# Counting the last eight edge groups in sixteen half steps in a graph-network kernel

## The diff under test

The number of groups is kept, but the last eight steps of counting (a group of four tiles each) become sixteen steps of two tiles: the eight first halves, in the same order by block, and then the eight second halves. The two needs of a first half are worked out on their own (half_lead, half_key, need[:, 2:4]); a second half waits for the needs of its group. VectorE, ScalarE and TensorE run the sixteen steps unrolled instead of in a loop, and each of them ends with an addition to CT.

```diff
@@ -36,11 +36,14 @@
 FILL = 2
 NTR = 2 * (FILL + E // HE + NB)
 CUT = NDBL // 2
-NSTEP = NDBL + NB
+NUNIT = NDBL + NB
+LATE = NUNIT - NB
+NSTEP = NUNIT + NB
 CODED = NDBL + 2 * NB
-HS_AT, BLK_AT, NEED_AT = 0, NSTEP, 2 * NSTEP
+HS_AT, BLK_AT, NEED_AT = 0, NUNIT, 2 * NUNIT
 COMP_NEED_AT = NEED_AT + 2 * NDBL
-ORDER_W = COMP_NEED_AT + 4 * NB
+HALF_NEED_AT = COMP_NEED_AT + 4 * NB
+ORDER_W = HALF_NEED_AT + 2 * NB
 COMP_PLACES = (11, 28, 45, 62)
 RW = 2 + H
 EPS = 1e-5
@@ -157,7 +160,7 @@
         pair_diag = ctf[0:NB, 5416:5424]
         both = ctf[:, 5424:5432]
         pick = ctf[:, 6144:8192].rearrange("p (b t) -> p b t", b=NB)
-        group_cum = ctf[:, 3584:3840]
+        group_cum, half_cum = ctf[:, 3584:3840], ctf[:, 3840:4096]
         rec_src = PV[:, :].rearrange("p (t r) -> p t r", r=RW)
         kvst = PR[:, :].rearrange("p (s w) -> p s w", s=2)
         kvst_v = kvst[:, :, C:KVW].rearrange("p s (h e) -> p s h e", e=DV)
@@ -221,6 +224,10 @@
                 return s * GT, GT
             if s < CUT + NB:
                 return CUT * GT + (s - CUT) * 2, 2
+            if s >= NUNIT:
+                return (s - NB - NB + NCOMP) * GT + 2, 2
+            if s >= LATE:
+                return (s - NB + NCOMP) * GT, 2
             return (s - NB + NCOMP) * GT, GT
 
         places = list(range(CUT)) + list(range(CUT + NCOMP, NG))
@@ -412,20 +419,23 @@
 
             for k in range(NSTEP):
                 t0, n = step_tiles(k)
-                half = sp.value_load(order_i[0:1, HS_AT + k:HS_AT + k + 1], min_val=0, max_val=(NTR - n) // 2)
-                if n == GT:
-                    k2 = k if k < CUT else k - NB
-                    where = [NEED_AT + a * NDBL + k2 for a in range(2)]
+                u = k if k < NUNIT else k - NB
+                half = sp.value_load(order_i[0:1, HS_AT + u:HS_AT + u + 1], min_val=0, max_val=(NTR - GT) // 2 + (CUT <= k < CUT + NB))
+                if CUT <= k < CUT + NB:
+                    where = [ORDER_W + a for a in range(2)]
+                elif LATE <= k < NUNIT:
+                    where = [HALF_NEED_AT + a * NB + k - LATE for a in range(2)]
                 else:
-                    where = [ORDER_W + a for a in range(2)]
-                if n == GT or k == CUT:
+                    where = [NEED_AT + a * NDBL + (u if u < CUT else u - NB) for a in range(2)]
+                if not CUT < k < CUT + NB:
                     need = [sp.value_load(order_i[0:1, w:w + 1], min_val=16 * 8, max_val=16 * EPP // 2) for w in where]
                     for a in range(2):
                         sp.wait_ge(scattered[a], need[a])
+                source = half * 2 + (2 if k >= NUNIT else 0)
                 if k >= 2:
                     sp.wait_ge(group_in[k % 2], 16 * (k // 2))
                 sp.dma_start(recs[:, t0:t0 + n, :],
-                             records.rearrange("(t p) r -> p t r", p=P)[:, bass.ds(half * 2, n), :]).then_inc(group_in[k % 2], 16)
+                             records.rearrange("(t p) r -> p t r", p=P)[:, bass.ds(source, n), :]).then_inc(group_in[k % 2], 16)
 
             sp.wait_ge(codes_made, 1)
             for i, (lo, hi) in enumerate(code_parts):
@@ -453,7 +463,7 @@
             sp.dma_start(W[:, 8:16, :].rearrange("p (k a) c -> p k (a c)", k=KC),
                          W1.rearrange("(k p) c -> p k c", p=P)).then_inc(ld_w1, 16)
             w2v = W2.rearrange("(k p) c -> p k c", p=P)
-            sp.wait_ge(agg_done, NSTEP)
+            sp.wait_ge(agg_done, NUNIT)
             sp.dma_start(W[:, 0:4, :], w2v[:, 0:4, :]).then_inc(ld_w2a, 16)
             sp.wait_ge(tile_full, first["z2T0"])
             sp.dma_start(W[:, 4:8, :], w2v[:, 4:8, :]).then_inc(ld_w2b, 16)
@@ -663,9 +673,11 @@
                     count_sources(g + a, a, (g + a) * GT)
             for g in range(CUT, CUT + NB):
                 count_sources(g, g % 2, *step_tiles(g))
-            with act.Fori(CUT + NB, NSTEP, 2) as g:
+            with act.Fori(CUT + NB, LATE, 2) as g:
                 for a in range(2):
                     count_sources(g + a, a, (g + (a - NB + NCOMP)) * GT)
+            for g in range(LATE, NSTEP):
+                count_sources(g, g % 2, *step_tiles(g))
 
 
             def exps(g):
@@ -831,7 +843,8 @@
             link(vec.tensor_copy(pad_i[:, :], tot8))
             link(vec.scalar_tensor_tensor(half8, end8, float(FILL), tot8, ALU.add, ALU.subtract))
             lead, key = small[:, 8, 0:1], small[:, 9, 0:1]
-            need = small[:, 10, 0:2]
+            need = small[:, 10, 0:4]
+            half_lead, half_key = small[:, 30, 0:1], small[:, 30, 1:2]
             lone8, pair8, pend8, pbeg8, lend8, lex8, edge8 = (small[:, 11 + i, :] for i in range(7))
             mine, lone_mine = small[:, 18, :], small[:, 19, :]
             facts, mine_facts = small[:, 20:24, :], small[:, 24:28, :]
@@ -859,17 +872,23 @@
             vec.tensor_copy(mineT, ps[0:NB, 2, 0:P]).then_inc(mineT_made, 1)
             link(vec.tensor_tensor(lead, half_p, begin_p, ALU.subtract))
             link(vec.scalar_tensor_tensor(lead, lead, float(HE), width_p, ALU.mult, ALU.add))
+            link(vec.tensor_scalar(half_lead, lead, -float(HE), None, ALU.add))
             dve.wait_ge(group_cum_ps, 1)
-            link(vec.tensor_scalar(group_cum, ps[:, 3, 0:EPP], lead, None, ALU.is_lt))
+            vec.tensor_scalar(group_cum, ps[:, 3, 0:EPP], lead, None, ALU.is_lt)
+            link(vec.tensor_scalar(half_cum, ps[:, 3, 0:EPP], half_lead, None, ALU.is_lt))
             dve.sem_inc(index_read, 1)
-            link(vec.tensor_reduce(key, group_cum, AX.X, ALU.add))
+            vec.tensor_reduce(key, group_cum, AX.X, ALU.add)
+            link(vec.tensor_reduce(half_key, half_cum, AX.X, ALU.add))
+            vec.tensor_tensor(half_key, half_key, filled, ALU.mult)
             link(vec.tensor_tensor(key, key, filled, ALU.mult))
-            vec.tensor_scalar(need[:, 0:1], key, 16.0, float(EPP + 15), ALU.add, ALU.min)
-            link(vec.tensor_scalar(need[:, 1:2], key, 8.0, float(EPP + 7), ALU.add, ALU.min))
-            vec.tensor_scalar(pad_i[:, 0:2], need, 16.0, None, ALU.max)
+            for i, k in enumerate((key, half_key)):
+                vec.tensor_scalar(need[:, 2 * i:2 * i + 1], k, 16.0, float(EPP + 15), ALU.add, ALU.min)
+                last = vec.tensor_scalar(need[:, 2 * i + 1:2 * i + 2], k, 8.0, float(EPP + 7), ALU.add, ALU.min)
+            link(last)
+            vec.tensor_scalar(pad_i[:, 0:4], need, 16.0, None, ALU.max)
             link(vec.scalar_tensor_tensor(key, key, float(P), iota_p[:, :], ALU.mult, ALU.add))
-            link(vec.tensor_scalar(pad_i[:, 0:2], pad_i[:, 0:2], 4, None, ALU.arith_shift_right))
-            link(vec.tensor_copy(need, pad_i[:, 0:2]))
+            link(vec.tensor_scalar(pad_i[:, 0:4], pad_i[:, 0:4], 4, None, ALU.arith_shift_right))
+            link(vec.tensor_copy(need, pad_i[:, 0:4]))
             link(vec.tensor_scalar(need, need, float(16 * 8), None, ALU.mult))
             vec.tensor_scalar(ranks[:, :], ident[:, 0:NDBL], key, None, ALU.mult).then_inc(keys_made, 1)
             roots = [0]
@@ -951,7 +970,7 @@
                 link(vec.memset(CT[:, b, :], 0.0))
             n = first["order"]
             dve.wait_ge(tile_full, n + 1)
-            vec.tensor_reduce(order_i[:, ORDER_W:ORDER_W + 2], ps[0:1, n % NBANK, COMP_NEED_AT:ORDER_W].rearrange(
+            vec.tensor_reduce(order_i[:, ORDER_W:ORDER_W + 2], ps[0:1, n % NBANK, COMP_NEED_AT:HALF_NEED_AT].rearrange(
                 "o (a h) -> o a h", a=2), AX.X, ALU.max)
             vec.tensor_copy(order_i[:, 0:ORDER_W], ps[0:1, n % NBANK, 0:ORDER_W]).then_inc(dve_drained, 1)
 
@@ -986,8 +1005,8 @@
                     last = vec.tensor_scalar(ohd[a][:, j, :], iota_c[:, :], tiles[:, j, 1:2], None, ALU.is_equal)
                 last.then_inc(count_dst_made, 1)
 
-            def count_flush(g, a, wait=True):
-                at = dve.value_load(order_i[0:1, bass.ds(g + BLK_AT, 1)], min_val=0, max_val=NB - 1)
+            def count_flush(g, a, wait=True, at=None):
+                at = dve.value_load(order_i[0:1, bass.ds((g if at is None else at) + BLK_AT, 1)], min_val=0, max_val=NB - 1)
                 dve.wait_ge(counts_ps, g + 1)
                 if wait:
                     dve.wait_ge(counts_added, g)
@@ -1004,11 +1023,14 @@
             for g in range(CUT, CUT + NB):
                 count_onehots(g, g % 2, *step_tiles(g))
                 count_flush(g - 1, 1 - g % 2)
-            with dve.Fori(CUT + NB - 1, NSTEP - 1, 2) as g:
+            with dve.Fori(CUT + NB - 1, LATE - 1, 2) as g:
                 for a in range(2):
                     count_onehots(g + (a + 1), a, (g + (a + 1 - NB + NCOMP)) * GT)
                     count_flush(g + a, 1 - a)
-            count_flush(NSTEP - 1, 1)
+            for g in range(LATE, NSTEP):
+                count_onehots(g, g % 2, *step_tiles(g))
```

(14 more changed lines are left out.)

## What the kernel has to compute

```python
src = jax.random.randint(_gk2, (32768,), 0, 1024)
dst = jax.random.randint(_gk3, (32768,), 0, 1024)     # sorted by dst, src permuted with it
# layer 0, row = src, col = dst, 8 heads of 64
scores = einsum('ehd,ehd->eh', q[row], k[col]) * scale + bias
p = exp(scores - segment_max(scores, row)[row])
alpha = p / segment_sum(p, row)[row]
x = x + segment_sum(alpha[:, :, None] * v[col], row).reshape(L, C) @ Wo + bo
x = x + silu(ln(x) @ W1 + b1) @ W2 + b2
# layers 1 to 3: mean over the edges that end in a node
agg = segment_sum(x[src], dst) / max(deg, 1)
h = x @ w_self.T + agg @ w_neigh.T + bias             # then a norm, and relu in layers 1 and 2
```

## Baseline

| | us |
|---|---|
| median of 3 runs | 1426.24 (1422.45 to 1430.64) |
| the profiled execution | 1430.77 |
| its span in the profile | 1428.8 |

### One profiled run, no edit

The page is one execution under the profiler, slowest core; times in us unless marked ns, Lnnn a source line. Parts: engine busy times, 40 slices in busy tenths (PEclk is TensorE's granted clock), DMA queues, the critical chain, the costliest instruction groups (busy, mean ns, idle before and its releaser), DMA issues.

```text
span 1428.8 us, 19158 instructions
## 1 busy us (share of the span) xinstructions
PE 1246.0 (87%) x4768; PEld 679.2 (48%) x4768; DVE 1002.4 (70%) x1649; ACT 694.9 (49%) x2322; POOL 653.7 (46%) x717
## 2 busy tenths in 40 slices
PE   3599666665587999999999999799999999998997
PEld 2445222221232666776776776444444444443443
DVE  7525799996789999999999999577220154124067
ACT  2204466664464999999999999522100100110010
POOL 5777777777042788888888887000000000000030
PEclk7799799998788999999999999999999999999999
DMA  9813011111032899999999999700101002000001
GB/s 324 252 64 108 7 13 13 10 8 8 7 134 71 302 341 336 348 334 345 343 352 333 358 341 328 259 30 0 59 12 48 0 0 74 0 0 0 0 15 45
DMA packets 116473, 200.93 MB, mean 141 GB/s; under 512 B 53536, under 2 KB 62496, under 8 KB 116128
## 3 DMA queue, kind: packets, MB, share of 16 engines
q0 software_dynamic: 47360, 145.06, 28.6%
q1 hardware_dynamic: 69024, 54.84, 13.5%
HBM read 184.44 MB, written 15.41 MB: 140 GB/s over the span
## 4 chain that ended last, share of the span: by engine, by line
PE 60%; POOL 17%; issue 9%; DVE 8%; DMA 3%; ACT 2%; DVEq 1%; SPq 0%; ACTq 0%; POOLq 0%
POOL records L509 17%; PE ps L1490 13%; PE ps L1560 12%; PE ps L1464 10%; PE ps L1535 4%; PE ps L1575 4%; PE ps L1573 4%; PE ps L1549 4%; DVE score L1028 2%; PE ps L1524 2%; PE ps L1587 2%; PE ps L1585 2%; DMA records<-PV,row_i 2%; PE ps L1441 1%; ACT PV L686 1%
## 5 line engine op out<-in xcount | busy, mean ns | idle before, releaser
L509 POOL DMA_INDIRECT records<-PV,row_i x256 | 265.7, 1038 | 91.4 <-issue 89.6
L569 POOL TENSOR_TENSOR Xw<-Xw,VECw 128x512 f32<-128x512 f32 x8 | 11.4, 1456 | 481.4 <-PE ps L1575 481.4
L1464 PE MATMUL ps<-W,ohT 128*128 x816 | 190.0, 383 | 8.4 <-DVE PR L1023 5.7
L1560 PE MATMUL ps<-CT,Xw 128*128 128x512 f32 x384 | 168.4, 601 | 2.3 <-DVE Xw L901 2.3
L530 POOL DMA_INDIRECT KV<-kv_table,dst_i x136 | 132.7, 976 | 75.4 <-PE ps L1444 38.5
L1028 DVE TENSOR_REDUCE score<-PR 128x32 f32<-128x2048 f32 x68 | 154.7, 2274 | 0.0
L583 ACT ACTIVATE std<-var_e 128x1 f32<-128x1 f32 (+2 forms) x35 | 7.1, 204 | 249.4 <-DVE var_e L879 249.4
L1407 PE MATMUL ps<-PR,oh_b 128*128 128x512 bf16 x272 | 72.2, 412 | 57.9 <-DVE PR L986 30.1
L1464 PEld LDWEIGHTS ps<-W,ohT 128*128 128x128 bf16 x816 | 77.8, 98 | 90.3 <-issue 13.6
L1560 PEld LDWEIGHTS ps<-CT,Xw 128*128 128x128 f32 x384 | 74.0, 193 | 95.8 <-issue 92.5
L644 ACT ACTIVATE TR<-iota_c,recs 128x128 bf16<-128x128 int16 x272 | 87.3, 390 | 43.3 <-DMA recs<-records 34.6
(11 more groups left out here) (273 smaller groups left out, 2337.7 us busy)
## 6 DMA issues: line engine op xcount, KB each, us to landing
inv_degree<-codes SPq DMA_DIRECT2D x68, 128.0 KB, 4.9
W<-weights_t SPq DMA_DIRECT2D x6, 1024.0 KB, 6.5
kv_table<-PR SPq DMA_DIRECT2D x8, 516.0 KB, 2.9
Xw<-in_x SPq DMA_DIRECT2D x2, 2048.0 KB, 10.3
records<-PV,row_i POOLq DMA_INDIRECT x256
weights_t<-ACC SPq DMA_DIRECT2D x3, 1024.0 KB, 7.1
weights_t<-KV SPq DMA_DIRECT2D x3, 1024.0 KB, 7.4
KV<-kv_table,dst_i POOLq DMA_INDIRECT x136, 6.1
```

The costliest lines, as they stand in the source:

```text
L509: nc.gpsimd.indirect_dma_start(out=records[:, :], out_offset=bass.IndirectOffsetOnAxis(ap=row_i[:, t:t + 1], axis=0), in_=rec_src[:, t, :] ...
L1464: last = mm(ps[:, j, :], ohT[:, g % 2, j, :], Qs[:, s, at[half], :], start=s == 0, stop=s == 2)
L1560: last = mm(bank, X[:, b, m % KC * P:(m % KC + 1) * P], CT[:, b, m // KC * HALF:(m // KC + 1) * HALF], start=b == 0, stop=b == NB - 1)
```

## A guess before measuring

After the scatter, SyncE's 2.33 us per half was taken as the bound: 362.1 + 15 x 2.33 = 397.1, plus 1.9, 0.9, 1.0 and 1.2, gives 402.1 against 389.8: +12.3 us, +10.0 with one early half. Predicted 1437 us, 1431 to 1441.

## Measured

The edit cost 0.73% of the run time.

| | before | after |
|---|---|---|
| median of 7 runs, us | 1423.87 (1421.01 to 1430.64) | 1438.24 (1432.47 to 1439.06) |
| ratio after / before | | 1.0073, 95% interval 1.0055 to 1.009 |
| span of the profiled execution, us | 1428.8 | 1437.1 |
| last scatter instruction starts (us in the profile) | 359.74 | 361.61 |
| last addition to CT ends | 389.8 | 401.9 |

The change makes the kernel slower. The ratio is 10.4 us of 1423.87, with an interval of 7.8 to 12.8 us. In the traces the stretch from the landing of the last scatter packet to the end of the last addition grew from 27.9 us (361.9 to 389.8) to 38.2 us (363.7 to 401.9), so by 10.3 us.

A forecast was written before the change was run, and what follows sets the result against it.

The forecast's parts named there:

- The end of counting moves the kernel's end: After the scatter: masks and gathers directly follow the last addition to the counts (389.8 us), so its shift moves the whole kernel.
- SyncE stops at the first need that isn't met: SyncE's fetch queue: needs are taken in order, so only first halves ahead of the first large block are early.
- blocks over 4096 edges have no early first half: Scatter's last steps: such blocks, estimated at half of all, complete their first half only there; smaller ones some 12 steps earlier.
- none or one would be early: First halves fetched before the scatter ends: probably none or one of eight, each early one taking 2.3 us off.
- Fetches 2.33 us apart, for halves too: SyncE after the scatter: three register loads per step, for halves too, so halves come every 2.33 us, slower than VectorE's 1.92.
- The last addition at 402.1 us with no early half: End of counting: last issue at 397.1, then landing, one-hots, matmuls and addition; 402.1 against 389.8, so +12.3 us.
- the longer setup was covered: Setup: the added small operations lie before the scatter, which covers them; no size given.
- A half costs VectorE 1.92 us, less than SyncE's pace: VectorE's counting: a half takes 1.92 us (265.37 to 267.29), against SyncE's 2.33 us per step.
- The other side: All eight first halves counted during the scatter: last issue 378.4, end about 383.4, kernel 1420 us; faster was given 0.05.

## Looking back

### Why the prediction was right

The forecast was 1437 us and slower, and the kernel took 1438.24 us (median of 7 runs) against 1423.87, ratio 1.0073 (1.0055 to 1.009).

**The main cause.** The split doubles the number of steps after the scatter's end (fifteen halves where there were eight groups), and each step costs SyncE the same, about 2.3 us, whether it brings two tiles or four. Before, that was hidden behind VectorE's 2.72 us for a group of four tiles; a half costs VectorE only 1.93, so SyncE's queue set the pace. From the landing of the last scatter packet to the last addition the kernel took 27.9 us before and 38.2 after: 10.3 us, which is the 10.4 us of the ratio. With the register loads of the needs moved to where SyncE idles, it took 33.1 us and the ratio was 1.0038; with the first halves sorted by what they need it was 32.9 us and 1.0034; with both it was 29.8 us and 1.0014, no longer measurably slower.

**Step by step.**

- *The end of counting moves the kernel's end.* Right. Against the kernel before, the stretch grew by 10.3 us with the change alone, by 5.0 with the halves sorted, by 5.2 with the needs loaded early and by 1.9 with both, and the ratios give 10.4, 4.8, 5.4 and 2.0 us, each good to about 2.5 us. Single profiled spans are less exact: what follows the last addition took 1039.0 us before and 1035.2 after, and 1032.3 to 1036.5 in the three experiments. Nothing that was changed explains these differences; there is one profile of each kernel, and their cause stays open.
- *SyncE stops at the first need that isn't met, and blocks over 4096 edges have no early first half; none or one would be early.* Right: one. With the order mended four were early. The reference's own inputs, drawn with seed 0, bear the mechanism out: by source node the eight blocks have 4030, 4098, 4154, 4055, 4067, 4175, 4008 and 4181 edges. Four are below 4096, as estimated, and the second, with 4098, stops the queue behind the first. That the large block stands second is luck of the draw; the estimate of "none or one" took either for likely.
- *Fetches 2.33 us apart, for halves too.* Right: 2.32. One step from the trace, 363.94 to 366.24 us: 0.43 us for the fetch and the gap behind it, twice 0.55 us for a register load (0.27) with its register work, and 0.77 us for the third load with the waits and the address behind it. With one load instead of three it fell to 1.22 us, by 1.10, which is the two loads at 0.55. The landing of a late half took 1.6 to 1.8 us with the needs loaded early, less than the 2.3 us that SyncE needed to get to the next one, so the transfer was not what held it back. The Trainium skill, "DMA: Bandwidth & Descriptors", section "Issuing engines are not separate DMA queues", calls the sequencer's time to initiate a DMA "usually small relative to the DMA itself". For the issuing instruction alone the trace agrees, 0.37 us against at least 1.6; with the register loads in front of it, it is 2.3 us against at most 1.8. The same page of the Trainium skill, section "Latency and other measured facts", gives a floor of about 600 ns for a tensor_load; the loads of one register took 262 to 280 ns here, 0.55 us with the register work up to the next load, and the measurement decides.
- *The last addition at 402.1 us with no early half.* It came at 401.9 with one early half; the early half took its 2.3 us off, and the scatter's last instruction was 1.9 us later in this profile, so it is by luck that the two figures agree so closely. That shift doesn't come from the setup: 1.1 us of it is there at the scatter's first instruction (15.6 us against 14.5), and with the same setup and the needs loaded early the first started at 14.5 and the last at 359.90 us, against 359.74 before. So the longer setup was covered, as forecast, though not because it lies before the scatter: in the changed kernel it works out the needs at 26 to 30 us, beside the scatter, which runs from 15.6 to 361.6.
- *A half costs VectorE 1.92 us, less than SyncE's pace.* Right: 1.93 us where SyncE was out of the way and TensorE at 2.4 GHz. But this leads to what the prediction left unsaid. Eight whole groups cost VectorE about 8 x 2.72 = 21.8 us (one group, 382.09 to 384.80, in the kernel before), sixteen halves 16 x 1.93 = 30.9. The split adds 9.1 us to the engine that sets the pace once SyncE doesn't. With both repairs the earliest half started 4.2 us before the scatter's last landing, where the first of the eight groups had started 2.2 us behind it: 6.4 us earlier, less than 9.1. The kernel before, the first group after the scatter and two later ones:

```profile
364.12 1.68 DVE L986 TENSOR_SCALAR PR<-iota_c,recs 128x1024 bf16<-128x1024 int16 x4 [6.55 <-DMA recs<-records]
...
382.09 1.66 DVE L986 TENSOR_SCALAR PR<-iota_c,recs 128x1024 bf16<-128x1024 int16 x4
383.67 1.21 DVE L994 TENSOR_TENSOR CT<-CT,ps 128x1024 f32 x1
384.80 1.67 DVE L986 TENSOR_SCALAR W<-iota_c,recs 128x1024 bf16<-128x1024 int16 x4
```

The other side that the prediction weighed, 1420 us if all eight first halves were counted under the scatter, was therefore out of reach with this order of steps, by an estimate from the same rows: in the changed kernel VectorE was free of the last whole group at 358.7 us and began the first late half at 365.8, and only three halves of 1.93 us fit between. No run had all eight needs met early.

### What to carry to other kernels

A step has a price that does not shrink with its data: here three register loads and a fetch on the queue that issues, and one 1.2 us addition on the engine that drains. Before halving steps to start earlier, multiply the number of steps left after the last input by what one step costs, on every engine and on the issuing queue, and take the largest product. And in a queue that waits in order, work is early only as far as everything ahead of it is, so sort by what each step needs before counting on an early start; here both repairs together only brought the time back to that of before.

### What the hardware showed besides

TensorE's clock moved between its two levels while it was fed in short bursts. The granted clock in the changed kernel, and with the needs loaded early (us of the stretch, busy us and count of each engine, then PEclk):

```profile
366.00:372.00 6.00, 4.19 (x10) 1.08 (x11) 5.25 (x9) 3.03 (x9) 0.60 (x1) 0.50 0.08 5
...
384.00:390.00 6.00, 3.51 (x11) 0.80 (x9) 5.09 (x10) 3.14 (x9) 0.00 (x0) 0.78 0.06 5
...
390.00:396.00 6.00, 4.94 (x11) 1.30 (x12) 5.52 (x8) 2.60 (x8) 0.00 (x0) 0.50 0.10 8
```
```profile
376.00:382.00 6.00, 3.35 (x14) 0.93 (x12) 6.00 (x10) 3.33 (x9) 0.00 (x0) 1.00 0.12 8
```

With a half every 2.3 us the clock went between 0.5 (1.2 GHz, four matmuls in 1.86 us) and full (2.4 GHz, 1.02 us) all through the stretch. With the needs loaded early, and with both repairs, halves came every 1.93 us and it stayed at full from 371.25 and from 363.60 us to the end of counting, the matmuls at 1.04 us. The pace alone doesn't decide it: with the first halves only sorted, five halves came 1.92 us apart, and the clock fell inside the fifth, before the pace changed:

```profile
369.94 1.56 PE L1432 MATMUL ps<-W,oh_b 128*128 128x512 bf16 x4 [0.89 <-DVE W L1006]
372.03 1.85 PE L1432 MATMUL ps<-PR,oh_b 128*128 128x512 bf16 x4 [0.52 <-ACT oh_b L666]
```

What made it fall there is open. The Trainium skill, "TensorE: Matmul & The Clock Gate", section "HAM oscillation — how this bites in real kernels", describes work shorter than the wait for its data falling back to the cold clock again and again; the changed kernel agrees, with 0.50, 0.78 and 0.50 in the three stretches, and with bursts of 1.02 us that had waits of 1.12, 1.25 and 1.76 us behind them when the clock fell. The fall after waits of 0.89 us, shorter than the burst of 1.04 before them, does not fit that description. The clock set no pace in the changed kernel: halves whose matmuls took 1.86 us and halves whose matmuls took 1.02 us came at the same 2.3 us.
